# One block for the three parts of a small transformer: the layers' tiles begin at step 13 of the first stage, the closing norm joins the last layer, and one ring of four PSUM slots serves all

## The chip, the cores and the metric

The kernel runs on one core of one Trainium2 chip. The metric is the device time of one execution in microseconds (us), as the median of three runs. All arithmetic on the tensors is fp32. The engines are written by their short names: PE is TensorE (PEld its weight loads), DVE is VectorE, ACT is ScalarE, POOL is GpSimd, SP is SyncE, which here only issues DMAs.

## What is computed

The input is two sequences of 1024 tokens with 128 channels. The reference, cut to what matters:

```python
x = x + _layernorm(_L0_attn_ref(_layernorm(x, axis=-1), Wqkv, Wproj, bproj), axis=-1)
x = x + _layernorm(_L0_ffn_ref(_layernorm(x, axis=-1), ...), axis=-1)

def _L0_attn_ref(x, Wqkv, Wproj, bproj):     # 16 heads of 8, the heads of one token attend to each other
    qkv = jnp.einsum('bnm,fm->bnf', x, Wqkv).reshape(b, n, 16, 24)
    q, k, v = (qkv[..., :8], qkv[..., 8:16], qkv[..., 16:])
    attn = jax.nn.softmax(jnp.einsum('bnhd,bngd->bnhg', q, k) / 8.0, axis=-1)
    out = jnp.einsum('bnhg,bngd->bnhd', attn, v).reshape(b, n, -1)
    return jnp.einsum('bni,mi->bnm', out, Wproj) + bproj

for i in range(6):                           # inside _L0_ffn_ref
    x = attn_layer(shift_tokens(x), ...) + x  # 16 heads of 64, rotary, windows of 32 tokens looking one window back
    x = ffn_layer(shift_tokens(x), ...) + x   # layernorm, 128 -> 2*341, a * gelu(gate), 341 -> 128
```

## The kernel before

The 2048 tokens are 16 **tiles** of 128 tokens; four tiles are a **group** of 512. The program is three parts, each a block of its own with its own PSUM tensors, and a block begins when all engines have left the one before.

**The first stage** (`first_attention`) runs 23 steps. At step s PE projects tile s+1 (`project`, L396) and sums the scores of tile s with 8 accumulating matmuls (L443); DVE and POOL make the products that these sum (`scores`, L325 and L193: DVE 7 of 16 query heads, POOL 9). DVE then takes the softmax of tile s-1 (`soft`, L332 and L338, ACT's exp at L288), the numerators and the output of tile s-2 (`outputs`, L359 and L364), and the value products of tile s-1 (`values`, L345 to L352, POOL's share at L201). What belongs to groups is called side work and is in `side_steps`: the first norm 4 steps ahead, the output transposed and projected at 4g+6, the second norm at 4g+7, the third at 4g+9, the shifted copy into `xsA` at 4g+10. A norm is a mean matmul (L407), DVE's subtraction (L318), ACT's square (L246), a variance matmul (L413), ACT's Ln and Exp (L251, L253) and a product on POOL. Each side unit is a half slot of a ring of three.

**The layers** (`layers`) are 96 tiles (6 layers of 16) in one stream of 107 steps. `LATE` says how many steps after its tile's first step a kind of unit comes, and `STEP` the order on PE within a step; each engine walks the same steps. Per tile: q and k projections (L941), their squares on ACT (L716), four rotary products on DVE (`rotate`, L826 and L829), lengths (L837), POOL's `join` (L674) and `scale` (L680), transposes of q and k (L955), v (L949), scores S (L962, L970), softmax on DVE (`soft`, L844 and L849, then L856), POOL's normalisation (L685), the transpose PT (L978) and the output O (L988). Per group: W (L995, at step 7 of its first tile), mean and var (L999 and L1002, step 8), the three h units (L1006, L1007, step 9) and y (L1011, step 10). Every unit goes into one slot of a PSUM `ring` of four slots of 1024 columns. `assign_slots` walks PE's order and gives each unit the slot that has been free longest by an assumed holding time (`HOLD`, counted in units of PE's order; ties go to the lower slot). PE waits until the last reader of the slot's previous unit has drained it. Step 1, 5, 9 and 13 of a layer have h units and are called h steps here, step 0, 4, 8 and 12 norm steps.

**Tables.** POOL multiplies the rotary tables of the next layer by its scales (`tables`, L663 and L667, six instructions) behind step 7 of each layer; those of layer 0 come at the start of the block.

**The finish** (`finish`) is a norm over all four groups, the residual, the transposes back to rows and four stores.

## Time and profile before

| what | value |
|---|---|
| median of 3 runs | 1823.33 us (1821.54 to 1832.94) |
| the profiled execution | 1833.4 us, of which the span is 1831.6 us |
| PE busy | 1689.8 us, 92% |
| DVE busy | 1377.3 us, 75% |
| POOL busy | 1134.5 us, 62% |
| ACT busy | 1041.1 us, 57% |
| mean granted TensorE clock | 0.967 of full speed |
| first stage, layers, finish in the span | 0 to 182.5, 182.5 to 1812, 1812 to 1831.6 us |

A share is over the whole span. The three parts have different limits, so the views of the next-to-last section are taken by stretch. Times in rows are microseconds from the start of the span unless marked ns. The profiled execution was about 10 us slower than the median of the runs, and every sum is made against the profiled one.

### The profile page before, as it was taken

What the parts mean: (1) busy time and instruction counts of PE and PEld (TensorE: products, weight loads), DVE (VectorE), ACT (ScalarE), POOL (GpSimd) and SP (SyncE); (2) the same over time, 40 slices, a digit from 0 to 9 for tenths busy, and PEclk for the clock granted to TensorE, in tenths of its full rate; (3) what the DMA queues carried; (4) which work ended last, traced back from release to release, by engine and by line L of the source; (5) the groups of instructions that cost most, each with busy time, mean ns of one, the idle gap of its engine ahead of it and who ended that gap; (6) DMA issues with size and microseconds to landing.
All of it is one profiled execution on the core that took longest, in us unless ns stands there. A gap on an engine that the chain in (4) does not pass through costs nothing. (4 is left out here: it accounts for less than half of the span.)

```text
span 1831.6 us, 67475 instructions
## 1 busy us (share of the span) xinstructions
PE 1689.8 (92%) x30124; PEld 1045.9 (57%) x30124; DVE 1377.3 (75%) x1486; ACT 1041.1 (57%) x1357; POOL 1134.5 (62%) x578
## 2 busy tenths in 40 slices
PE   6774899999999998999999999999999999999986
PEld 4551465656555665666656565565656665666552
DVE  2972897787777877778868778778787887887832
ACT  2223565567556556556657656566756765665643
POOL 4763987565656666567656667656675665665611
PEclk9996899999999999999999999999999999999988
DMA  5000122122222112221213222213221221221210
GB/s 149 1 1 0 38 71 54 37 54 85 66 54 54 48 44 89 65 52 50 55 49 88 65 56 54 54 37 90 66 65 37 55 54 48 65 70 40 54 37 23
DMA packets 75892, 99.55 MB, mean 54 GB/s; under 512 B 22486, under 2 KB 35540, under 8 KB 75476
## 3 DMA queue, kind: packets, MB, share of 16 engines
q1 hardware_dynamic: 74916, 94.91, 19.0%
q8 instruction: 238, 3.90, 0.9%
q14 instruction: 50, 0.41, 0.1%
q10 hardware_dynamic: 688, 0.33, 0.1%
HBM read 18.64 MB, written 1.05 MB: 11 GB/s over the span
## 5 line engine op out<-in xcount | busy, mean ns | idle before, releaser
L674 POOL TENSOR_TENSOR rot<-rot 128x1024 f32<-128x1024 f32 x192 | 453.1, 2371 | 279.9 <-DVE rot L829 279.8
L680 POOL TENSOR_TENSOR rot<-rot,rsqrt 128x1024 f32<-128x1024 f32 x192 | 363.8, 1916 | 262.1 <-ACT rsqrt L725 262.1
L941 PE MATMUL ring<-w_qkv,xsA 128*128 128x512 f32 x768 | 373.2, 610 | 4.5 <-PEq L154 4.5
L716 ACT ACTIVATE squares<-ring 128x1024 f32<-128x1024 f32 x192 | 197.1, 1027 | 195.9 <-PE ring L941 195.5
L826 DVE TENSOR_TENSOR rot<-ring,rope_layer 128x1024 f32<-128x1024 f32 x192 | 234.7, 1222 | 90.2 <-ACT squares L716 77.6
L829 DVE TENSOR_TENSOR rot<-ring,rope_layer 128x1024 f32<-128x1024 f32 x192 | 233.0, 1214 | 0.0
L844 DVE TENSOR_REDUCE nmax_l<-ring 128x16 f32<-128x1024 f32 x96 | 117.2, 1220 | 154.0 <-PE ring L970 154.0
L837 DVE TENSOR_REDUCE ss<-squares 128x16 f32<-128x1024 f32 x192 | 220.4, 1189 | 0.2 <-issue 0.2
L955 PE MATMUL ring<-ident,rot 128*128 128x128 f32 x1536 | 208.6, 280 | 12.7 <-POOL rot L680 7.2
L988 PEld LDWEIGHTS ring<-pT,v_win 64*64 64x64 f32 x9216 | 194.2, 138 | 45.1 <-issue 45.1
L988 PE MATMUL ring<-pT,v_win 64*64 64x32 f32 x9216 | 206.2, 223 | 13.2 <-issue 13.2
L955 PEld LDWEIGHTS ring<-ident,rot 128*128 128x128 f32 x1536 | 175.2, 143 | 68.7 <-issue 56.4
L710 ACT ACTIVATE oT_grp<-ring 128x1024 f32<-128x1024 f32 x96 | 98.4, 1026 | 183.7 <-PE ring L988 183.6
L941 PEld LDWEIGHTS ring<-w_qkv,xsA 128*128 128x128 f32 x768 | 134.0, 192 | 120.0 <-issue 113.4
L988 PE MATMUL ring<-pT,v_tok 64*64 64x32 f32 x3072 | 192.9, 222 | 2.5 <-issue 2.5
L685 POOL TENSOR_TENSOR l_prob<-l_prob,rsum 128x1024 f32<-128x1024 f32 x96 | 182.9, 1905 | 12.5 <-DVE rsum L858 12.5
L949 PE MATMUL ring<-w_qkv,xsA 128*128 128x512 f32 x384 | 182.4, 597 | 0.3 <-ACT qT L710 0.3
L970 PE MATMUL ring<-kT,qT 64*32 64x64 f32 x12288 | 145.1, 224 | 31.8 <-issue 31.8
L995 PE MATMUL ring<-oT_grp,w_o 128*128 128x512 f32 x384 | 168.8, 592 | 0.0
L988 PEld LDWEIGHTS ring<-pT,v_tok 64*64 64x64 f32 x3072 | 164.3, 138 | 2.1 <-issue 2.1
L970 PEld LDWEIGHTS ring<-kT,qT 64*32 64x32 f32 x12288 | 140.4, 105 | 40.1 <-issue 35.1
L710 ACT ACTIVATE v_tok<-ring 128x1024 f32<-128x1024 f32 x96 | 98.0, 1021 | 91.8 <-PE ring L949 91.5
(122 smaller groups left out, 2429.5 us busy)
## 6 DMA issues: line engine op xcount, KB each, us to landing
v_win<-v_tok SPq DMA_DIRECT2D x384, 128.0 KB, 2.4
v_win<-v_tok SPq DMA_DIRECT2D x384, 64.0 KB, 2.1
w_qkv<-in_L_ffn_Wqkv SPq DMA_DIRECT2D x18, 512.0 KB, 6.5
w_o<-in_L_ffn_Wo SPq DMA_DIRECT2D x24, 128.0 KB, 3.4
w<-in_L_ffn_W SPq DMA_DIRECT2D x6, 341.0 KB
xin<-in_L_attn_x SPq DMA_DIRECT2D x4, 256.0 KB, 4.6
rope<-in_rope SPq DMA_DIRECT2D x1, 1024.0 KB, 7.1
out<-e_rows SPq DMA_DIRECT2D x4, 256.0 KB, 2.3
```

Of the source, the lines that this page charges most:

```text
L674: nc.gpsimd.tensor_tensor(rot[:, x, n % 2, :], rot[:, x, n % 2, :], rot2[:, x, :], ALU.add).then_inc(rot_ready[x], 1)
L680: nc.gpsimd.tensor_tensor(hv, hv, yv[:, x * HEADS:(x + 1) * HEADS, None].broadcast_to([P, HEADS, DH]), ALU.mult).then_inc(unit_ready[x], 1)
L685: nc.gpsimd.tensor_tensor(prob[:, n % 2], prob[:, n % 2], rs[:, n % 2, :, :, None].broadcast_to([P, NC, 2, 2 * WIN]), ALU.mult).then_inc(p ...
L710: nc.scalar.activation(out, unit(kind, n) if in_ is None else in_, ACT.Copy).then_inc(drained[slot(kind, n)], 1)
L716: nc.scalar.activation(sqr[:, x, :], unit("qk"[x], n), ACT.Square).then_inc(sq_ready[x], 1)
L826: nc.vector.tensor_tensor(heads(rot[:, x, n % 2, :]), heads(unit(kind, n)), table(0), ALU.mult).then_inc(t1_ready[x], 1)
L829: nc.vector.tensor_tensor(heads(rot2[:, x, :]), heads(unit(kind, n))[:, :, ::-1, :], table(1), ALU.mult).then_inc(drained[slot(kind, n)], 1)
L837: nc.vector.tensor_reduce(ss[:, x * HEADS:(x + 1) * HEADS], sqr[:, x, :].rearrange("p (h d) -> p h d", h=HEADS), AX.X, ALU.add).then_inc(s ...
L941: m = nc.tensor.matmul(ps[:, h * GT:(h + 1) * GT], c.xsA[:, tile_col(n):tile_col(n) + P], wt.qkv[:, layer % 2, f:f + GT], start=True, stop ...
L955: m = nc.tensor.transpose(ps[:, ch * P:(ch + 1) * P], rot[:, x, n % 2, ch * P:(ch + 1) * P], c.ident[:])
L970: m = nc.tensor.matmul(ps[32 * j:32 * j + 32, r * GT + ch * 64:r * GT + ch * 64 + 64], qT[64 * r:64 * r + 64, ch, 32 * j:32 * j + 32], kT[ ...
L988: m = nc.tensor.matmul(ps[64 * a:64 * a + 64, col:col + 32], window(n, j, r)[:, ch + a, :], pT[64 * r:64 * r + 64, ch + a, 32 * j:32 * j + ...
```

## The change

The three functions become one, `network`, with one block, and the ring of four slots holds every unit of PSUM, those of the first stage and of the finish too. One list of steps runs from -1 to 118.

- The first stage's tile s has its scores in step s. Its softmax, value products and output all come in step s+1 (before, the output came in step s+2). The q and k columns (`tq`) and the v columns with the scores (`ts`) are two units. Within a step the order on PE is the next tile's `tq`, then `ot`, `pr` and the mean units, `ts`, then the variance units, then the layers' units.
- `START = 13`: tile n of the layers has its q and k in step 13+n. Steps 13 to 16 hold work of first-stage tiles and of layer tiles, steps 15, 16, 18, 19, 20 and 22 group work of the first stage as well.
- The finish becomes the units `emean`, `evar` and `rows` of each group, one and two steps behind the group's last y. `emean` and `evar` stand between v or var and S.
- `tables` of the next layer moves from behind step 7 to behind step 13 of the layer; those of layer 0 come behind step 1 of the first stage.
- `HOLD` of var goes from 2 to 3; ACT's Ln drains the var unit, before its Exp did.
- The first stage works in buffers of the layers (w_o, w1 and w2 in one tensor `w_late`, the half of `w_qkv` and of `rope_layer` that layer 1 uses, `xsF`, the hidden buffer). So the weights w_o and the FFN's of layer 0 are loaded behind tile 4 of the layers, and w_qkv of layer 1 behind tile 8.

```diff
...
-    parts = {-4: ("mean0", "var0"), -3: ("xn",), 6: ("oT", "proj"), 7: ("mean1", "var1"), 8: ("x1",), 9: ("mean2", "var2"), 10: ("xT2",)}
-LATE = {"q": 0, "k": 0, "v": 1, "qT": 1, "kT": 1, "S": 1, "PT": 3, "O": 3, "W": 7, "mean": 8, "var": 8, "h": 9, "y": 10}
-STEP = ("q", "PT", "k", "qT", "W", "O", "kT", "mean", "y", "v", "var", "S", "h")
-HOLD = {'q': 4, 'k': 3, 'S': 2, 'var': 2, 'kT': 1, 'mean': 1, 'h2': 2, 'qT': 1, 'h1': 2, 'PT': 1}
+START = 13
+FIRST = {"tq": -1, "ts": 0, "mean0": -4, "var0": -4, "ot": 7, "pr": 7, "mean1": 8, "var1": 8, "mean2": 10, "var2": 10}
+LAYER = {"q": 0, "k": 0, "v": 1, "qT": 1, "kT": 1, "S": 1, "PT": 3, "O": 3, "W": 7, "mean": 8, "var": 8, "h": 9, "y": 10}
+END = {"emean": 11, "evar": 11, "rows": 12}
+STEP = ("tq", "ot", "pr", "mean0", "mean1", "mean2", "ts", "var0", "var2", "var1", "q", "PT", "k", "qT", "W", "O", "kT", "mean", "y", "v", "var", "emean", "rows", "evar", "S", "h")
+HOLD = {"q": 4, "k": 3, "S": 2, "var": 3, "kT": 1, "mean": 1, "h2": 2, "qT": 1, "h1": 2, "PT": 1, "tq": 1, "ts": 1}
+UNTIL = {"tq": 0, "ts": 3}
+LATE = {**FIRST, **{k: START + v for k, v in LAYER.items()}, **{k: START + (DEPTH - 1) * LT + v for k, v in END.items()}}
+LAST = START + TILES + 10
...
+def at(s, kind):
+    per = TPG if kind in GROUP_KINDS else 1
+    n, r = divmod(s - LATE[kind], per)
+    first = 1 if kind in ("mean0", "var0") else 0
+    count = (TILES if kind in LAYER else NT) if per == 1 else (GROUPS if kind in LAYER else NG)
+    return n if r == 0 and first <= n < count else None
...
+    order = [("xin", 0), ("win", 0), ("mean0", 0), ("var0", 0), ("xin", 1), ("xin", 2), ("xin", 3)]
+    begin = {}
+    for s in range(-1, LAST):
+        begin[s] = len(order)
+        for kind in STEP:
+            n = at(s, kind)
+            if n is not None:
+                order += [(f"h{ch}", n) for ch in range(len(FCH))] if kind == "h" else [(kind, n)]
+    return order, begin
...
+    free, used, where = [0] * RING, [0] * RING, {}
+    for k, (kind, n) in enumerate(ORDER):
+        s = min(range(RING), key=lambda r: (free[r], r))
+        where[kind, n] = (s, used[s])
+        until = BEGIN[n + LATE[kind] + 1] + UNTIL[kind] if kind in UNTIL else k
+        free[s], used[s] = until + 1 + HOLD.get(kind, 1), used[s] + 1
+    return where
...
+    spare = rope[:, 1, :, :, :, :].rearrange("p x k t d -> p (x k t d)")
+    sd1 = spare[:, 0:3 * GT].rearrange("p (n t) -> p n t", n=3)
+    prob1 = spare[:, 3 * GT:].rearrange("p (b h g) -> p b h g", b=2, h=H1)
+    qk_prod = [ap.rearrange("p (d h g) -> p d h g", d=D1, h=H1) for ap in (wt.qkv[:, 1, 0:D1 * H1 * H1], ffn_buf[:, 0:D1 * H1 * H1])]
+    pv_prod = [ap.rearrange("p (h d g) -> p h d g", h=H1, d=D1) for ap in (wt.late[:, 0:D1 * H1 * H1], c.xsF[:, 0:D1 * H1 * H1])]
...
+                if n == 4:
+                    sp.wait_ge(num_ready, NT - 1)
+                    wt.load_wo(sp, 0)
+                    wt.load_ffn(sp, 0)
+                if n == 8:
+                    sp.wait_ge(filled["ts"], NT)
+                    sp.wait_ge(filled["ot"], NG)
+                    for part in range(3):
...
-                    if i % LT == 7 and i // LT + 1 < DEPTH:
-                        tables(i // LT + 1)
+            for s in range(-1, LAST):
+                each(head_products, at(s, "ts"))
+                each(value_products, at(s - 1, "ts"))
+                each(normal_input, at(s - 1, "var0"))
+                each(residual, at(s - 1, "var1"))
+                each(normal_output, at(s - 1, "var2"))
+                each(lambda n: join(0, n), at(s, "q"))
+                each(lambda n: join(1, n), at(s, "k"))
+                each(normalise, at(s - 1, "S"))
+                each(lambda n: scale(0, n), at(s, "q"))
+                each(lambda n: scale(1, n), at(s, "k"))
+                each(final_scale, at(s, "evar"))
+                if s == 1:
+                    tables(0)
+                i = s - START
+                if 0 <= i < TILES and i % LT == 13 and i // LT + 1 < DEPTH:
+                    tables(i // LT + 1)
...
+            for s in range(-1, LAST):
+                each(token_exp, at(s - 1, "ts"))
+                each(copy_qk, at(s, "tq"))
+                each(token_columns, at(s, "ot"))
+                each(add_bias, at(s, "pr"))
+                each(lambda g: norm_square(0, g), at(s, "mean0"))
+                each(lambda g: norm_square(1, g), at(s, "mean1"))
+                each(copy_v, at(s, "ts"))
+                each(lambda g: norm_square(2, g), at(s, "mean2"))
+                each(lambda g: norm_rstd(0, g), at(s, "var0"))
+                each(lambda g: norm_rstd(1, g), at(s, "var1"))
+                each(lambda g: norm_rstd(2, g), at(s, "var2"))
+                each(first_shift, at(s - 1, "var2"))
...
-                for s in range(STEPS):
-                    if s < NT:
-                        scores(s)
-                    if 0 <= s - 1 < NT:
-                        soft(s - 1)
-                    if 0 <= s - 2 < NT:
-                        outputs(s - 2)
-                    if 0 <= s - 1 < NT:
-                        values(s - 1)
+            for s in range(-1, LAST):
+                each(token_soft, at(s - 1, "ts"))
+                each(head_products, at(s, "ts"))
+                each(value_products, at(s - 1, "ts"))
+                each(lambda g: centre(0, g), at(s, "mean0"))
+                each(lambda g: centre(1, g), at(s, "mean1"))
+                each(lambda g: centre(2, g), at(s, "mean2"))
+                each(token_outputs, at(s - 1, "ts"))
+                each(lambda n: rotate(0, n), at(s, "q"))
+                each(lambda n: rotate(1, n), at(s, "k"))
...
+                each(affine, at(s, "var"))
+                each(final_centre, at(s, "emean"))
+                each(soft, at(s, "S"))
+                each(gates, at(s, "h"))
+                each(final_residual, at(s, "evar"))
...
+                elif kind == "tq":
+                    pe.wait_ge(xn1_ready, n // TPG + 1)
+                    if n == 0:
+                        pe.wait_ge(wT_ready, 1)
+                    m = nc.tensor.matmul(ps[:, 0:2 * P], token_columns(n), wT[:, 0:2 * P], start=True, stop=True)
+                elif kind == "ts":
+                    nc.tensor.matmul(ps[:, GT:GT + P], token_columns(n), wT[:, 2 * P:], start=True, stop=True).then_inc(filled["tv"], 1)
+                    pe.wait_ge(qk_pool, n + 1)
+                    pe.wait_ge(*read("tq", n))
+                    for d in range(D1):
+                        m = nc.tensor.matmul(ps[:, 0:H1 * H1], c.ident[:], qk_prod[n % 2][:, d, :, :], start=(d == 0), stop=(d == D1 - 1))
...
+                elif kind == "emean":
+                    pe.wait_ge(*read("y", GROUPS - NG + n))
+                    m = nc.tensor.matmul(ps[:, 0:GT], c.ones_d[:], c.xT[:, cols(n)], start=True, stop=True)
+                elif kind == "evar":
+                    pe.wait_ge(esq_ready, n + 1)
+                    m = nc.tensor.matmul(ps[:, 0:GT], c.ones_d[:], last[:, 1, n % 2, :], start=True, stop=True)
+                elif kind == "rows":
+                    pe.wait_ge(z_ready, n + 1)
+                    m = rows_to_columns(ps, last[:, 0, n % 2, :].rearrange("p (t d) -> p t d", t=TPG))
...
-        first_attention(nc, c, x, wqkv1, wproj, bproj, wt)
-        layers(nc, c, wt)
-        finish(nc, c, out)
+        network(nc, ctx, c, wt, x, wqkv1, wproj, bproj, out)
```

The order of instructions at three places. **POOL, layer 0, the tables**: before, from the scaling of tile 6.

```order
L680 TENSOR_TENSOR rot<-rot,rsqrt 128x1024 x2
L674 TENSOR_TENSOR rot<-rot,rot2 128x1024 x2
L685 TENSOR_TENSOR l_prob<-l_prob,rsum 128x1024
L680 TENSOR_TENSOR rot<-rot,rsqrt 128x1024 x2
L663 TENSOR_TENSOR rope_layer<-rope,qk_scales 128x512
L667 TENSOR_TENSOR rope_layer<-rope,qk_scales 128x8x32 x2
L663 TENSOR_TENSOR rope_layer<-rope,qk_scales 128x512
L667 TENSOR_TENSOR rope_layer<-rope,qk_scales 128x8x32 x2
L674 TENSOR_TENSOR rot<-rot,rot2 128x1024 x2
```

After, from the scaling of tile 12:

```order
L411 TENSOR_TENSOR rot<-rot,rsqrt 128x1024 x2
L405 TENSOR_TENSOR rot<-rot,rot2 128x1024 x2
L416 TENSOR_TENSOR l_prob<-l_prob,rsum 128x1024
L411 TENSOR_TENSOR rot<-rot,rsqrt 128x1024 x2
L394 TENSOR_TENSOR rope_layer<-rope,qk_scales 128x512
L398 TENSOR_TENSOR rope_layer<-rope,qk_scales 128x8x32 x2
L394 TENSOR_TENSOR rope_layer<-rope,qk_scales 128x512
L398 TENSOR_TENSOR rope_layer<-rope,qk_scales 128x8x32 x2
L405 TENSOR_TENSOR rot<-rot,rot2 128x1024 x2
```

The six table instructions of layer 1 stood between the scaling of tile 7 and the joins of tile 8; they now stand between the scaling of tile 13 and the joins of tile 14.

**PE, from the variance unit of a norm step into the h step after it** (group 10), with the semaphores waited for. Before:

```order
L1002 MATMUL ring<-f_sd,ones_d 128x512 [waits f_sq_ready,slot2_drained]
L962 MATMUL ring<-mask,identb 32x512 [waits slot1_drained]
L962 MATMUL ring<-mask,identb 32x512 x7
L970 MATMUL ring<-kT,qT 32x64 [waits slot1_drained,slot3_drained]
L970 MATMUL ring<-kT,qT 32x64 x63
L941 MATMUL ring<-w_qkv,xsA 128x512 [waits slot3_drained]
L941 MATMUL ring<-w_qkv,xsA 128x512
L978 MATMUL ring<-ident,l_prob 128x128 [waits pnorm_ready,slot0_drained]
L978 MATMUL ring<-ident,l_prob 128x128 x7
L941 MATMUL ring<-w_qkv,xsA 128x512 [waits slot2_drained]
L941 MATMUL ring<-w_qkv,xsA 128x512
```

After:

```order
L985 MATMUL ring<-f_norm,ones_d 128x512 [waits f_sq_ready,slot2_drained]
L945 MATMUL ring<-mask,identb 32x512 [waits slot0_drained]
L945 MATMUL ring<-mask,identb 32x512 x7
L953 MATMUL ring<-kT,qT 32x64 [waits slot0_drained,slot3_drained]
L953 MATMUL ring<-kT,qT 32x64 x63
L922 MATMUL ring<-w_qkv,xsA 128x512 [waits slot3_drained]
L922 MATMUL ring<-w_qkv,xsA 128x512
L961 MATMUL ring<-ident,l_prob 128x128 [waits pnorm_ready,slot1_drained]
L961 MATMUL ring<-ident,l_prob 128x128 x7
L922 MATMUL ring<-w_qkv,xsA 128x512 [waits slot0_drained]
L922 MATMUL ring<-w_qkv,xsA 128x512
```

The k unit of the h step (the second w_qkv unit) took the slot of the variance unit; it now takes slot 0, which is the slot of the S unit just before, and waits for DVE to drain that.

**PE, the last first-stage steps with the first layer tiles** (steps 13 and 14). In the program before the layers' first unit stands behind the last unit of the first stage:

```order
L407 MATMUL side_ps<-x,ones_d 128x512 [waits side1_drained,p_x1_ready]
L413 MATMUL side_ps<-sd,ones_d 128x512 [waits side2_drained,p_sq_ready]
L154 UNCONDITIONAL_BRANCH
L919 UNCONDITIONAL_BRANCH [waits barrier_Pool_Activation_PE_DVE_SP_release]
L941 MATMUL ring<-w_qkv,xsA 128x512 [waits w_qk_loaded0]
L941 MATMUL ring<-w_qkv,xsA 128x512
L941 MATMUL ring<-w_qkv,xsA 128x512 [waits w_qk_loaded0]
L941 MATMUL ring<-w_qkv,xsA 128x512 x5
```

After:

```order
L903 MATMUL ring<-f_hidden,ident 128x256 x7
L922 MATMUL ring<-w_qkv,xsA 128x512 [waits w_qk_loaded0,xsA_ready,slot2_drained]
L922 MATMUL ring<-w_qkv,xsA 128x512
L922 MATMUL ring<-w_qkv,xsA 128x512 [waits w_qk_loaded0,slot1_drained]
L922 MATMUL ring<-w_qkv,xsA 128x512
L897 MATMUL ring<-wT,xT 128x256 [waits xn1_ready,slot0_drained]
L888 MATMUL ring<-x,ones_d 128x512 [waits x1_ready,slot1_drained]
L899 MATMUL ring<-wT,xT 128x128 [waits slot1_drained]
L903 MATMUL ring<-w_qkv,ident 128x256 [waits slot0_drained,qk_pool]
L903 MATMUL ring<-w_qkv,ident 128x256 x7
L892 MATMUL ring<-rope_layer,ones_d 128x512 [waits sq1_ready,slot2_drained]
L922 MATMUL ring<-w_qkv,xsA 128x512 [waits slot2_drained]
```

The first two w_qkv units (q and k of tile 0) stand ahead of the scores of tiles 14 and 15. The v and score unit of tile 14 (L899) waits for slot 1, which the mean unit ahead of it holds; the second q unit waits for slot 2, which the variance unit ahead of it holds.

## Rows read from the trace of the kernel before

**Rows 1.** Busy time in stretches of the span; the first row names the columns.

```profile
core 0: us, PE busy (x) PEld busy (x) DVE busy (x) ACT busy (x) POOL busy (x), PEclk, DMA share, GB/s
...
150.00:182.50 32.50, 15.39 (x19) 4.43 (x19) 4.38 (x5) 9.46 (x16) 7.27 (x7) 0.50 0.00 0
560.00:1700.00 1140.00, 1105.02 (x21205) 685.34 (x21204) 912.71 (x961) 699.65 (x894) 731.97 (x364) 0.99 0.22 58
```

**Rows 2.** DVE in time: the score products of tiles 0 and 13 (start, duration).

```profile
21.21 1.09 DVE L325 TENSOR_TENSOR qk_prod<-qkv_ps,qkv 128x896 f32<-128x896 f32 x1 [7.78 <-ACT qkv L295]
...
115.35 1.03 DVE L325 TENSOR_TENSOR qk_prod<-qkv_ps,qkv 128x896 f32<-128x896 f32 x1
```

**Rows 3.** All engines in time: one plain step of the first stage.

```profile
51.40 0.41 DVE L332 TENSOR_REDUCE nmax<-score_ps 128x16 f32<-128x256 f32 x1
...
51.71 3.72 PE L443 MATMUL score_ps<-qk_prod,ident 128*128 128x256 f32 x16 [0.76 <-POOL qk_prod L193]
...
52.19 2.28 DVE L359 TENSOR_REDUCE score_ps<-pv_prod 128x128 f32<-128x2048 f32 x1
...
52.80 2.62 POOL L201 TENSOR_TENSOR pv_prod<-prob,qkv 128x1152 f32<-128x1152 f32 x1 [1.13 <-ACT prob L288]
...
54.71 1.08 DVE L345 TENSOR_TENSOR pv_prod<-prob,qkv_ps 128x896 f32<-128x896 f32 x1
```

**Rows 4.** The same view: side work, and a score unit at the lower clock.

```profile
109.53 0.63 ACT L246 ACTIVATE sd<-xc 128x512 f32<-128x512 f32 x1 [4.08 <-DVE xc L318]
...
111.38 0.69 ACT L251 ACTIVATE sd<-side_ps,eps 128x512 f32<-128x512 f32 x1 [1.22 <-PE side_ps L413]
...
120.47 6.50 PE L443 MATMUL score_ps<-qk_prod,ident 128*128 128x256 f32 x16 [4.38 <-POOL qk_prod L193]
...
126.80 1.02 PE L407 MATMUL side_ps<-x,ones_d 128*128 128x512 f32 x2
```

**Rows 5.** Groups by line: busy us, mean ns of one, idle before.

```profile
L941 PE MATMUL ring<-w_qkv,xsA 128*128 128x512 f32 x768 | 373.2, 610 | 4.5 <-PEq L154 4.5
L716 ACT ACTIVATE squares<-ring 128x1024 f32<-128x1024 f32 x192 | 197.1, 1027 | 195.9 <-PE ring L941 195.5
L826 DVE TENSOR_TENSOR rot<-ring,rope_layer 128x1024 f32<-128x1024 f32 x192 | 234.7, 1222 | 90.2 <-ACT squares L716 77.6
...
L837 DVE TENSOR_REDUCE ss<-squares 128x16 f32<-128x1024 f32 x192 | 220.4, 1189 | 0.2 <-issue 0.2
```

**Rows 6.** DVE in time: rotary products of layer tiles 0 and 11.

```profile
187.79 1.23 DVE L826 TENSOR_TENSOR rot<-ring,rope_layer 128x1024 f32<-128x1024 f32 x1 [12.60 <-POOL rope_layer L667]
...
335.75 1.23 DVE L826 TENSOR_TENSOR rot<-ring,rope_layer 128x1024 f32<-128x1024 f32 x1 [0.49 <-ACT squares L716]
```

**Rows 7.** DVE in time: rotary products of layer 1 (steps 8, 9) and 5.

```profile
554.54 1.22 DVE L826 TENSOR_TENSOR rot<-ring,rope_layer 128x1024 f32<-128x1024 f32 x1 [0.49 <-ACT squares L716]
...
571.92 1.22 DVE L826 TENSOR_TENSOR rot<-ring,rope_layer 128x1024 f32<-128x1024 f32 x1
...
1554.42 1.23 DVE L826 TENSOR_TENSOR rot<-ring,rope_layer 128x1024 f32<-128x1024 f32 x1 [0.49 <-ACT squares L716]
```

**Rows 8.** POOL in time: the first join of the step behind an h step.

```profile
1589.80 2.38 POOL L674 TENSOR_TENSOR rot<-rot 128x1024 f32<-128x1024 f32 x1 [8.04 <-DVE rot L829]
```

**Rows 9.** All engines: softmax, k unit, first rotary product of an h step.

```profile
1567.16 1.23 DVE L849 TENSOR_TENSOR l_prob<-ring,nmax_l 128x1024 f32<-128x1024 f32 x1
...
1567.54 1.02 PE L941 MATMUL ring<-w_qkv,xsA 128*128 128x512 f32 x2
...
1568.31 1.21 DVE L826 TENSOR_TENSOR rot<-ring,rope_layer 128x1024 f32<-128x1024 f32 x1
```

**Rows 10.** All engines: last y, first store, last copy of the finish.

```profile
1810.74 0.75 DVE L893 SCALAR_TENSOR_TENSOR xT<-ring,b,xT 128x512 f32<-128x512 f32 x1 [1.22 <-PE ring L1011]
...
1821.41 7.85 SPq L1032 DMA_DIRECT2D out<-e_rows  x4
...
1828.26 0.60 ACT L1070 ACTIVATE e_rows<-fin_ps 128x512 f32<-128x512 f32 x1 [1.71 <-PE fin_ps L1045]
```

1478 lines of the change are left out of this document (660 added, 818 removed).

## The prediction, made before the changed kernel was run

> **What bounds the kernel now.** I read the stretches first [rows 1]. From 560 to 1700 us PE is busy 1105.02 of 1140 us and DVE 912.71: the layers are PE's, and whatever makes PE wait there is paid in full. From 150 to 182.5 us PE is busy 15.39 of 32.5 us at a granted clock of 0.50, DVE 4.38, POOL 7.27: chains of the last two groups with nobody else at work. The chain of waits that ended last is below 1% for every engine and tells nothing, so I went by stretches and by the order of time. The first rotary product of the layers is at 187.79 [rows 6] and the score products of first-stage tile 13, the step at which the layers may now begin, at 115.35 [rows 2]. These 72 us are what the change can reach at the front. The rest is small: the finish, from the last y at 1810.74 to the span's end at 1831.6 [rows 10], and the tables.
>
> All sums are against the profiled execution, 1833.4 us with a span of 1831.6; its median sibling took 1823.33, so a difference found here is put on 1823.33.
>
> **The first stage up to step 13.** Before, 115.35 - 21.21 = 94.1 us for thirteen steps [rows 2]. The changed step has its output in the same step as the value products, and the output waits for POOL's share. From the plain step [rows 3]: softmax from 51.40 to 52.26, the next tile's products 1.08, POOL's value products from 52.80 for 2.62, so to 55.4, then the output, 2.5 (52.19 to 54.71). That closes at 58.1, a period of 6.75 us, with DVE waiting some 0.5 for POOL. Scores of 3.72 begin behind the products and end before that. On top:
> - The tables of layer 0 now stand in POOL's queue in step 1: six products, 5.2 us, of which about 4.8 delay step 2.
> - In steps 1, 5, 9, 11 and 13 ACT does Ln and Exp (0.69 and about 0.6, [rows 4]) of the variance unit ahead of the softmax's exp: 1.45 each in 1 and 5, 2.75 in 9 where there are two, about 0.5 in 11, hidden in part by what follows.
> - `pr` of step 7 and 11 waits for ACT's copy of `ot`, and in step 8 the score unit's slot is held by a mean unit that DVE subtracts only behind its value products: 1.8 each. Mean units in 4, 10 and 12 stand ahead of the scores: 0.2 to 0.7.
> The twelve steps 1 to 12 make 12 x 6.75 = 81, plus 4.8, 5.7, 5.4 and 1.2: 98 us. The start is quicker by about 2.4, since the first transposes wait for two loads and not for all. I get the softmax of step 1 at 25.0 and the beginning of step 13 at 123.1, against 114.5 before (115.35 less 0.86).
>
> **Steps 13 to 23.** The same eleven layer steps took 335.75 - 187.79 = 148.0 us before [rows 6]. What the first stage adds to each, walked with rows 3 to 5:
> - Step 13, +7.5: softmax, products, value products and output of two first-stage tiles are 6.2 us of DVE ahead of the rotary products.
> - Step 14, +16.1: the worst. Its score unit waits for the slot of the mean unit (4.4 us into the step), the second q waits for the variance unit's Ln (10.3), then q, qT, kT and v follow each other through slot 2, each waiting for a rotary pair (2 x 1.22), a copy of about 1 or two of them. S ends near 24.5 and the step at 27.1, where tile 1 took 11.0.
> - Step 15, +10.6: PE has scores, `ot` and `pr` ahead of q, DVE 6.2 us more. Step 16, +9.4: value products, output and a subtraction (5 us of DVE), and q behind mean, subtraction, square and variance.
> - Steps 18, 20 and 22, +5.5 each: mean and variance now have no score unit between them, so PE waits for DVE's softmax to end, the subtraction and the square of 0.63, twice 1.02 for the units themselves. Step 19, +2.5 (`ot`, copy, `pr`). Steps 17 and 21, +0.3 and +0.8 (POOL's residual of 2.5).
> Sum 64. Tile 11's rotary products then come at 123.1 + 148 + 64 = 335, and I add 5 for PE at its lower level in steps 13 to 16, where it waits as it did at 116 to 120 before the 6.50 us score unit [rows 4]: 340, against 335.75. So the 72 us of overlap are used up: **+5**. The bounds: if the slot waits of steps 13 to 16 were free, DVE's own load would be left, 6.2 x 4, and the front would gain 15; if the lower clock holds through half of the sixteen score units, 8 x 2.8 (6.50 against 3.72) makes it lose 25.
>
> **The tables, -16.** Step 8 of layer 1, behind the tables, lasts from 554.54 to 571.92, 17.4 us; a norm step without them, step 4 of layer 5, from 1554.42 to 1568.31, 13.9 [rows 7, 9]. It is the same in layers 2, 3 and 4: 4 x 3.5 = 14 (in layer 0 the tables are hidden by another stall). In the step behind an h step POOL stands idle 8.04 us before its first join [rows 8], because DVE's gates and PE's h units come in between, and the tables' 5.2 us fit. The step after the tables is longer by 3.5, 2.4, 0.2 and 0.9 than its like, twice with PE at its lower level after the stall; I count 2 of these 7. Bounds -14 and -21.
>
> **The ring in the h steps, +12.** With the new hold of the variance unit, the k unit of the h step ties between two slots and takes that of the S unit just before: 20 of the 24 h steps. DVE drains S at 1567.16 + 1.23 = 1568.39; PE began the k unit at 1567.54 [rows 9]. In ten of the twenty before, k would so wait 0.93, in six not at all (a stall ahead of S had delayed PE), in four the tables confuse it. With the tables gone I take 13 x 0.93. Bounds 0 and 20 x 0.93 = 19. This is the cost that nobody hides: PE is busy 97%.
>
> The Trainium skill ("Trainium Kernel Development and Optimization", Best Practices) says that consistent bubbles can mean that PSUM ran out. Here the stretch of the layers shows no room for such a bubble before. By that rule alone the order of slots would be free, and this term 0.
>
> **The finish, +4.** The first group's chain takes 1821.41 - 1810.74 = 10.7 us to its store, the block's change of 0.5 in it, and from the last copy's end (1828.86) to the end is 2.7 [rows 10]. Alone, the last group needs 10.2 + 2.7 = 12.9 in place of 20.9: -8. But the two units of groups 0 and 1 now stand in W steps, where PE has no idle time: 2 x 1.02, and between them the subtraction and the square, 1.8, in which PE waits; with 0.65 for `rows` 4.5 each. That of group 2 puts 3 into the chain of the last group. Together +12 - 8. Bounds -4 (if PE's waits there are hidden) and +8.
>
> SP gets three more waits, each for something done two steps earlier, and loads of layer 0's w_o two steps ahead of their use: nothing.
>
> **Sum**: 5 - 16 + 12 + 4 = **+5 us**, 1828.
>
> **Rivals.**
> 1. *The overlap pays* (0.32). DVE and POOL have idle time in both parts, and my walk lines up waits that may pass each other. For it: the layers' own first steps ran at 9 to 11.4 us although every unit waits for another engine; against: four slots for seven to twelve units a step. Front -15 to -30, the rest as above or better: 1793 to 1808, middle 1802.
> 2. *The lower clock spreads* (0.24), the slower side. Place: steps 1 to 16. A score unit at 1.2 GHz is longer by 2.8 us, PE is then what DVE waits for, and q, k and v of the overlapped tiles double from 0.61 for a matmul [rows 5]. The stretch 150 to 182.5 ran at 0.50 with PE busy under half [rows 1]. From seven score units on it costs over 18 us; with ten units and three tiles' q, k, v and transposes, 28 + 10, some of it counted: 1852.
> The Trainium skill ("TensorE: Matmul & The Clock Gate", The HAM clock gate) says that the default state is throttled and that activity releases it; the 0.50 of that idle stretch agrees. It speaks against a first stage with more PE waits per step.
> 3. *The k unit's slot costs nothing* (inside the forecast): 1816.
> 4. *The layers don't begin at step 13* (0.02, in rival 2): if `xsA` or a slot came late, q of tile 0 would wait as before, and steps 13 to 23 would pass twice.
>
> **How the numbers follow.** The forecast, the front about even, has 0.44 and spans 1810 to 1841. A measurement of this kernel tells about 1% from no change, 18 us. Faster than 1805: rival 1, 0.32. Slower than 1842: rival 2, 0.24. A range that leaves out at most 2 in 10 takes the middle of both: 1793 to 1853.
>
> **What would show it.** The first `rot` product at DVE some 13 us into step 13, near 136, and tile 11's near 340; step 14 over 25 us; the steps behind tables (14 of layers 0 to 4) no longer than others; in h steps PE idle about 0.9 before the k unit, released by DVE's softmax; evar behind ACT in steps 11 and 15 of the last layer. It is wrong if tile 11's product comes before 320 or after 365, or if the layers' later steps change by other than -16 and +12.

## Result and profile after

The changed kernel took 1838.47 us (median of 9 runs, 1835.18 to 1848.97). The kernel before, run beside it, took 1831.23 (9 runs, 1821.54 to 1834.18). The ratio is 1.006, 95% interval 1.0033 to 1.0086: slower by 0.6%, or 11 us of 1833 (6 to 16), inside the 1% that was called no change. The profiled execution took 1838.47 us with a span of 1836.6, against 1833.4 and 1831.6 before: +5.0 in the span. The rows below are from these two executions.

The stretches of the kernel after; the first two answer to [rows 1], the last three are steps 13, 14 and 15 (a step is counted from the first-stage softmax in it):

```profile
core 0: us, PE busy (x) PEld busy (x) DVE busy (x) ACT busy (x) POOL busy (x), PEclk, DMA share, GB/s
150.00:182.50 32.50, 23.59 (x203) 14.39 (x203) 16.79 (x19) 10.07 (x16) 14.35 (x7) 0.83 0.09 25
560.00:1700.00 1140.00, 1110.73 (x21570) 687.57 (x21562) 902.96 (x968) 708.78 (x906) 736.52 (x370) 1.00 0.22 58
124.00:139.50 15.50, 8.16 (x29) 5.07 (x28) 13.04 (x15) 4.11 (x7) 9.72 (x5) 0.93 0.01 2
139.50:172.50 33.00, 23.12 (x192) 13.61 (x192) 16.26 (x20) 9.12 (x16) 15.72 (x9) 0.72 0.02 4
172.50:196.00 23.50, 18.20 (x186) 10.79 (x186) 17.25 (x20) 9.73 (x15) 16.03 (x9) 0.85 0.13 36
```

The once idle stretch is now full of work. But in the overlapped steps no engine is busy all the time: in step 14 PE, the busiest, works 23.12 of 33.0 us. DVE in time; L671 is the head of a first-stage softmax and marks the begin of steps 13, 14, 15 and 16, L720 the rotary product of layer tile 0, then of tile 11 and of tile 16 [rows 2, 6]:

```profile
123.89 0.41 DVE L671 TENSOR_REDUCE nmax<-ring 128x16 f32<-128x256 f32 x1
...
132.40 1.22 DVE L720 TENSOR_TENSOR rot<-ring,rope_layer 128x1024 f32<-128x1024 f32 x1 [1.33 <-ACT squares L511]
...
139.51 0.41 DVE L671 TENSOR_REDUCE nmax<-ring 128x16 f32<-128x256 f32 x1
...
172.49 0.41 DVE L671 TENSOR_REDUCE nmax<-ring 128x16 f32<-128x256 f32 x1
...
196.10 0.41 DVE L671 TENSOR_REDUCE nmax<-ring 128x16 f32<-128x256 f32 x1
...
353.75 1.21 DVE L720 TENSOR_TENSOR rot<-ring,rope_layer 128x1024 f32<-128x1024 f32 x1
...
436.97 1.22 DVE L720 TENSOR_TENSOR rot<-ring,rope_layer 128x1024 f32<-128x1024 f32 x1 [1.67 <-ACT squares L511]
```

The layers begin 55.4 us sooner (132.40 against 187.79), and at tile 11 they are 18.0 us late (353.75 against 335.75). PE in step 14:

```profile
141.44 1.22 PE L897 MATMUL ring<-wT,xT 128*128 128x256 f32 x2 [8.32 <-DVE w_qkv L665]
142.45 1.92 PE L888 MATMUL ring<-x,ones_d 128*128 128x512 f32 x2
145.14 0.80 PE L899 MATMUL ring<-wT,xT 128*128 128x128 f32 x2 [0.78 <-DVE xT L657]
146.12 6.08 PE L903 MATMUL ring<-w_qkv,ident 128*128 128x256 f32 x16 [0.19 <-POOL w_qkv L356]
152.04 1.02 PE L892 MATMUL ring<-rope_layer,ones_d 128*128 128x512 f32 x2
153.84 3.70 PE L922 MATMUL ring<-w_qkv,xsA 128*128 128x512 f32 x8 [0.78 <-ACT rope_layer L470]
159.33 1.09 PE L936 MATMUL ring<-ident,rot 128*128 128x128 f32 x8 [1.79 <-DVE rot L723]
161.54 1.97 PE L936 MATMUL ring<-ident,rot 128*128 128x128 f32 x8 [1.11 <-ACT qT L456]
```

A unit's wait for its slot is read from the releaser: the `tq` unit at 141.44 waits 8.32 us for DVE's products (L665), which drain the last `tq` and stand behind the whole rotation of tile 0; the slot of the first stage's v and score unit (L899) waits for the subtraction (L657), q's for ACT's Ln (L470), qT's for a rotary product (L723). The score unit (L903) takes 6.08 us, at 1.2 GHz in most of it; at the full clock such units take 3.62 to 3.72.

The page's group of the q and k units, which answers to L941 in [rows 5], and an h step of the last layer, as in [rows 9]:

```profile
L922 PE MATMUL ring<-w_qkv,xsA 128*128 128x512 f32 x768 | 377.0, 613 | 12.4 <-DVE l_prob L743 7.9
```

```profile
1565.70 1.23 DVE L743 TENSOR_TENSOR l_prob<-ring,nmax_l 128x1024 f32<-128x1024 f32 x1
...
1566.98 1.98 PE L922 MATMUL ring<-w_qkv,xsA 128*128 128x512 f32 x4 [0.69 <-DVE l_prob L743]
```

The k unit of the h step now waits for the softmax to drain S. The 7.9 us are 11 such waits, 0.72 on average. The last group's chain, as in [rows 10]:

```profile
1823.05 0.75 DVE L796 SCALAR_TENSOR_TENSOR xT<-ring,b,xT 128x512 f32<-128x512 f32 x1 [1.22 <-PE ring L994]
...
1833.23 0.60 ACT L456 ACTIVATE w_qkv<-ring 128x512 f32<-128x512 f32 x1 [3.40 <-PE ring L861]
```

From the last y to the end of the span are 13.6 us, before 20.9.

The whole difference, from the first rotary products of the layers, read as above:

| us | before | after | difference |
|---|---|---|---|
| start to tile 16 (layer 1) | 421.4 | 437.0 | +15.6 |
| layers 1 to 4 | 1066.2 | 1051.2 | -15.0 |
| layer 5 to the last y | 323.1 | 334.8 | +11.7 |
| last y to the end | 20.9 | 13.6 | -7.3 |

### The profile page after: what moved, and what is told of

It is laid out like the page before. It is cut to its first block, busy times and chain, and to the rows that moved or that the text cites. A ratio compares the mean times of both kernels' runs of the same rounds, so it can differ in the third digit from the quotient of the medians.

```text
span 1836.6 us, 67567 instructions
## 1 busy us (share of the span) xinstructions
PE 1693.1 (92%) x30156; PEld 1048.0 (57%) x30156; DVE 1363.9 (74%) x1488; ACT 1040.4 (57%) x1371; POOL 1131.1 (62%) x577
## 4 chain that ended last, share of the span: by engine, by line
PE 82%; DVE 6%; issue 6%; ACT 2%; POOL 2%; DMA 0%; SPq 0%; POOLq 0%; DVEq 0%; ACTq 0%
PE ring L922 17%; PE ring L971 10%; PE ring L936 10%; PE ring L978 9%; PE ring L930 9%; PE ring L953 6%; PE ring L961 4%; PE ring L989 4%; PE ring L990 3%; PE ring L994 3%; PE ring L903 2%; PE ring L945 1%; PE ring L985 1%; DVE nmax_l L738 1%; PE ring L982 1%
## 5 line engine op out<-in xcount | busy, mean ns | idle before, releaser
L922 PE MATMUL ring<-w_qkv,xsA 128*128 128x512 f32 x768 | 377.0, 613 | 12.4 <-DVE l_prob L743 7.9
L720 DVE TENSOR_TENSOR rot<-ring,rope_layer 128x1024 f32<-128x1024 f32 x192 | 234.9, 1223 | 130.3 <-ACT squares L511 130.2
L723 DVE TENSOR_TENSOR rot<-ring,rope_layer 128x1024 f32<-128x1024 f32 x192 | 233.0, 1214 | 0.0
L971 PEld LDWEIGHTS ring<-pT,v_win 64*64 64x64 f32 x9216 | 189.9, 136 | 38.4 <-issue 36.7
L971 PE MATMUL ring<-pT,v_win 64*64 64x32 f32 x9216 | 201.2, 221 | 8.0 <-issue 6.7
L971 PE MATMUL ring<-pT,v_tok 64*64 64x32 f32 x3072 | 188.4, 220 | 2.0 <-issue 2.0
L930 PE MATMUL ring<-w_qkv,xsA 128*128 128x512 f32 x384 | 185.0, 605 | 2.4 <-ACT kT L538 1.4
L978 PE MATMUL ring<-oT_grp,w_late 128*128 128x512 f32 x384 | 168.8, 592 | 0.0
L953 PE MATMUL ring<-kT,qT 64*32 64x64 f32 x12288 | 143.7, 225 | 22.2 <-issue 22.2
```

Of the source, the lines that this page charges most:

```text
L720: nc.vector.tensor_tensor(heads(rot[:, x, n % 2, :]), heads(unit(kind, n)), table(0), ALU.mult).then_inc(t1_ready[x], 1)
L723: nc.vector.tensor_tensor(heads(rot2[:, x, :]), heads(unit(kind, n))[:, :, ::-1, :], table(1), ALU.mult).then_inc(drained[slot(kind, n)], 1)
L922: m = nc.tensor.matmul(ps[:, h * GT:(h + 1) * GT], c.xsA[:, tile_col(n):tile_col(n) + P], wt.qkv[:, layer % 2, f:f + GT], start=True, stop ...
L930: m = nc.tensor.matmul(ps[:, r * GT:(r + 1) * GT], c.xsA[:, tile_col(n):tile_col(n) + P], wv[:, r, :, :], start=True, stop=True)
L953: m = nc.tensor.matmul(ps[32 * j:32 * j + 32, r * GT + ch * 64:r * GT + ch * 64 + 64], qT[64 * r:64 * r + 64, ch, 32 * j:32 * j + 32], kT[ ...
L971: m = nc.tensor.matmul(ps[64 * a:64 * a + 64, col:col + 32], window(n, j, r)[:, ch + a, :], pT[64 * r:64 * r + 64, ch + a, 32 * j:32 * j + ...
```

## Experiments

A difference between two kernels below is that of their ratios to the kernel before, times 1833 us; its interval is their two taken together (square root of the sum of squares). The table has, from each profiled execution, where tile 0, tile 11 and layer 1 begin (first rotary product), how long layers 1 to 4 last, and the span.

| kernel | tile 0 | tile 11 | layer 1 | layers 1-4 | span | ratio to before, 95% |
|---|---|---|---|---|---|---|
| before | 187.8 | 335.8 | 421.4 | 1066.2 | 1831.6 | 1 |
| after | 132.4 | 353.8 | 437.0 | 1051.2 | 1836.6 | 1.0060 (1.0033 to 1.0086) |
| e1_hold2 | 133.0 | 354.2 | 436.2 | 1048.8 | 1837.7 | 1.0017 (0.9998 to 1.0037) |
| e2_tables7 | 132.9 | 351.6 | 434.8 | 1064.8 | 1848.7 | 1.0134 (1.0108 to 1.0160) |
| e3_start17 | 159.9 | 338.9 | 425.3 | 1059.1 | 1835.5 | 0.9997 (0.9977 to 1.0017) |
| e4_start23 | 191.1 | 341.4 | 425.7 | 1053.8 | 1829.4 | 0.9985 (0.9966 to 1.0005) |
| e5_before13 | 186.0 | 333.7 | 418.8 | 1056.3 | 1819.1 | 0.9958 (0.9933 to 0.9984) |
| e6_late17 | 159.7 | 325.9 | 410.3 | 1048.2 | 1807.4 | 0.9900 (0.9870 to 0.9931) |
| e7_warm | 142.6 | 353.5 | 437.9 | 1064.5 | 1853.0 | 1.0134 (1.0092 to 1.0177) |
| e8_spread17 | 155.5 | 334.7 | 419.3 | 1051.4 | 1818.3 | 0.9952 (0.9927 to 0.9976) |
| e9_finish12 | 132.6 | 351.8 | 435.0 | 1060.1 | 1839.2 | 1.0036 (1.0015 to 1.0057) |
| e10_best17 | 151.5 | 316.5 | 400.0 | 1048.1 | 1789.7 | 0.9813 (0.9788 to 0.9838) |
| e11_late13 | 132.7 | 331.1 | 414.5 | 1052.7 | 1815.0 | 0.9940 (0.9916 to 0.9964) |
| e12_best16 | 150.2 | 315.2 | 398.5 | 1051.4 | 1792.9 | 0.9802 (0.9776 to 0.9829) |

Layers 1 to 4 scatter by some 10 us between kernels that are alike there (1051.2, 1059.1, 1060.1); the front does not. Part of the scatter is idle time of PE in which it waits for nothing that the profile shows; it is called an issue gap here, and the last section is about it. So the four layers are split into PE's busy time, its waits for another engine, and its issue gaps:

| us in layers 1 to 4 | PE busy | PE waits | issue gaps | sum |
|---|---|---|---|---|
| before | 1032.9 | 5.6 | 27.7 | 1066.2 |
| after | 1024.2 | 5.7 | 21.3 | 1051.2 |
| e1_hold2 | 1021.7 | 0.0 | 27.0 | 1048.8 |
| e2_tables7 | 1026.8 | 10.1 | 27.9 | 1064.8 |
| e5_before13 | 1027.2 | 0.0 | 29.1 | 1056.3 |
| e7_warm | 1030.0 | 6.7 | 27.8 | 1064.5 |

The work of PE is the same in all six; it is busy for longer where its granted clock was low for longer (before 27 us of the four layers, after 7).

**e1_hold2, the ring term.**

```diff
-"S": 2, "var": 3,
+"S": 2, "var": 2,
```

> The changed kernel with the hold of the variance unit back at 2. In 20 of the 24 h steps the k unit then takes the slot of the variance unit and no longer that of the S unit just ahead of it. By the ring term of the prediction the h steps shorten from 17.8 to 16.8 us (in the kernel before they are 16.8), and the time falls by 12 to 20 us, to some 1820. The rival, that the wait is hidden by what follows (PE would stand before the q or S unit instead), expects h steps that shorten and norm or y steps that lengthen by as much: no change of the time within 3 us.

1835.6 us, 8 us (plus or minus 6) below the changed kernel. The h steps without an issue gap are 16.8 us again, and the group's row has no wait for the softmax left:

```profile
L922 PE MATMUL ring<-w_qkv,xsA 128*128 128x512 f32 x768 | 375.2, 611 | 4.8 <-issue 3.7
```

So the wait is paid, at about its idle time of 7.9 us. Layers 1 to 4 of the one trace are only 2.4 us shorter, but by the split above PE's waits fall by 5.7 and its busy time by 2.6, 8.3 together, and 5.7 us more of issue gaps hide that. Expected were 12 to 20. The Trainium skill ("Trainium Kernel Development and Optimization", Best Practices) says that consistent bubbles can mean that SBUF or PSUM ran out. The trace agrees in that these bubbles, 11 of 0.72 us, are waits for a PSUM slot; but the amount of PSUM is the same in both kernels, and only the order in which units take it opened them.

**e2_tables7 and e5_before13, the tables term.**

```diff
-                if 0 <= i < TILES and i % LT == 13 and i // LT + 1 < DEPTH:
+                if 0 <= i < TILES and i % LT == (7 if i >= LT else 13) and i // LT + 1 < DEPTH:
```

> The changed kernel with the tables of layers 2 to 5 back behind step 7 of the layer ahead (those of layer 1 stay behind step 13 of layer 0, since their buffer is still in use). By the tables term, step 8 of layers 1 to 4 goes from about 14.4 (mean of the four) to 17.4 us, and the time rises by 12 to 16 us. The rival, that the long step 8 of the kernel before came of its slots and not of POOL's queue, expects step 8 unchanged and the time within 3 us.

It rose by 13.6 us (plus or minus 7). Layers 1 to 4 rose by 13.6 too, but that agreement is chance: 6.6 of it are issue gaps, and waits (4.4) and busy time (2.5) give 6.9. Step 8 of layers 1 to 3 took 17.4, 17.4 and 16.5 us against 14.3, 16.4 and 15.7; in layer 4 it stayed at 13.9, so the tables cost nothing to be seen there.

```diff
 # in the kernel before
-                    if i % LT == 7 and i // LT + 1 < DEPTH:
+                    if i % LT == 13 and i // LT + 1 < DEPTH:
```

> The kernel before with one edit: the tables of the next layer behind step 13 and no longer behind step 7 of each layer. By the tables term of the prediction, step 8 of layers 1 to 4 falls from 17.4 us to about 14 and no later step grows by more than 0.5: the time falls by 14 us (bounds 14 and 21), to 0.992 of the kernel before. The tables in the changed kernel put back behind step 7 (step 8 at 18.9, 17.4, 16.5 and 17.3 by the stretches that followed, against 14.0 to 16.4 without) support some 6 to 13 us only, since steps 8 without tables were not 13.9 in every layer. The rival, that another work of POOL or a slot then ends the same step late, expects under 5 us.

It fell by 8 us (plus or minus 5), step 8 of layers 1 to 4 from 17.4 or 17.5 to 13.9, 13.9, 14.7 and 16.2, and the four layers by 9.9: waits by 5.6, busy time by 5.7, with 1.4 more of issue gaps. Both directions agree: the move is worth 8 to 14 us by the times, and 7 to 11 by the two traces with issue gaps set aside. The lower figure in this expectation, 6 to 13 us, is the better one: in layers 3 and 4 the step has other causes besides.

**e3_start17 and e4_start23, does the overlap pay?**

```diff
-START = 13
+START = 17        # e4_start23: 23
```

> The changed kernel with START = 17: no step holds the scores or the softmax of a first-stage tile and a tile of the layers. If overlapping steps 13 to 16 costs more than it hides, as the front term says (steps 14 and 15 took 33.0 and 23.6 us), then steps 13 to 16 take about 7, 7, 7 and 9 us, the first rotary product comes near 160 in place of 132.4, tile 11's near 327 in place of 353.7, and the time falls by 20 to 30 us. The rival, that the overlap does pay and the late tile 11 has another cause (the group work of steps 18 to 22), expects the four steps' 28 us to be lost: tile 11 at 360 or later and a slower kernel.

> The changed kernel with START = 23: no overlap at all, the layers begin where the first stage has ended, as in the kernel before but within one block. By the front term the steps cost what they do alone: first rotary product near 183, the eleven steps after it 148 us as before, tile 11 near 331, and the time falls by 15 to 25 us against the changed kernel. If START = 17 gives more, the overlap of the group work alone (steps 18 to 22) pays; if the two are even, no overlap pays here. The rival (overlap pays throughout) expects a kernel that is slower by 20 us or more.

They fell by 12 and 14 us (plus or minus 6 each). Beginning four or ten steps later costs nothing. With START = 23 the layers' first eleven steps took 150.3 us, as alone before (148.0). But tile 0 came at 191.1, not 183, and with START = 17 tile 11 at 338.9, not 327: in both places the rows show PE waiting. PE's lines in the stretch from 159 to 339 us with START = 17, the one of the variance units of the first stage:

```profile
L892 PE MATMUL ring<-rope_layer,ones_d 128*128 128x512 f32 x6 | 6.1, 1127 | 15.3 <-ACT rope_layer L465 15.3
```

15.3 us idle before six matmuls, for ACT's square, and behind them q. And with START = 23 the last two groups' chains run one unit at a time, at 1.2 GHz (2.04 us for a unit that takes 1.02 elsewhere):

```profile
159.96 2.04 PE L888 MATMUL ring<-x,ones_d 128*128 128x512 f32 x2 [4.21 <-POOL x L374]
162.04 0.69 DVE L657 TENSOR_TENSOR xT<-x,ring 128x512 f32<-128x512 f32 x1 [5.99 <-PE ring L888]
...
163.53 2.05 PE L892 MATMUL ring<-rope_layer,ones_d 128*128 128x512 f32 x2 [1.53 <-ACT rope_layer L465]
```

```profile
155.00:186.00 31.00, 15.95 (x20) 4.97 (x20) 3.08 (x5) 8.15 (x13) 6.31 (x5) 0.50 0.00 0
```

The granted clock is 0.50 for 31 us in which PE is half idle. This agrees with the Trainium skill ("TensorE: Matmul & The Clock Gate", The HAM clock gate), by which the throttled level is the default.

**e6_late17, the group norms placed as the layers' own.** In `STEP` var1 and var2 go behind v and var, pr behind q; ACT's order follows (`add_bias` behind the square of q, `norm_rstd` of the second and third norm behind `values`).

```diff
-STEP = ("tq", "ot", "pr", "mean0", "mean1", "mean2", "ts", "var0", "var2", "var1", "q", "PT", ... "v", "var", "emean", ...)
+STEP = ("tq", "ot", "mean0", "mean1", "mean2", "ts", "var0", "q", "pr", "PT", ... "v", "var", "var2", "var1", "emean", ...)
```

> START = 17, and in the steps that hold a tile of the layers the second and third norm of the first stage stand as the layers' own norms do: the variance unit behind v (ACT's Ln and Exp behind the copy of v), and pr behind q. Against START = 17 alone (steps 17 to 21 took 14.0, 15.2, 18.6, 11.8 and 21.7 us, where the tiles of the layers alone took 9.3, 11.0, 11.4, 11.4 and 11.4): if what the overlap costs there is PE waiting in order for mean, subtraction, square and variance, these steps shrink by 4 to 6 us in each of the four with side units, tile 11 comes near 320 in place of 338.9 and the time falls by 15 to 20 us. The rival, that DVE's and ACT's load or the slots set these steps, expects under 5 us.

1812.19 us, 18 (plus or minus 7) below START = 17 alone. Tile 11 came at 325.9, 13.0 sooner, a little less than the 15.3 us of idle time, of which nothing is left. The edit moves ACT's Ln, Exp and bias along with PE's units, so the two queues are not told apart. From rotary product to rotary product, the intervals that begin at tiles 0, 2 and 4 went from 14.0, 18.6 and 21.7 us to 9.4, 13.7 and 15.4 (alone 9.3, 11.4, 11.4); the one at tile 1, in which pr stands, grew from 15.2 to 17.1.

**e11_late13, the same with START = 13.**

> START = 13 as in the changed kernel, with the side units late (variance behind v, pr behind q) and nothing else. It tells where the steps 14 (33.0 us) and 15 (23.6 us) come from. If PE standing in order before mean, subtraction, square and variance ahead of q is the larger part, step 14 shrinks by 5 us or more, steps 18, 20 and 22 by 4 to 6 each, and tile 11 comes at 335 or before: some 1820. If it is the chain of slots among scores, q, k, v and DVE's order, step 14 stays within 3 us and only the later steps gain: tile 11 near 342 and 1826.

1821.87 us, 22 (plus or minus 7) below the changed kernel; tile 11 at 331.05. Step 14 went from 33.0 to 29.5 (the softmax units at 139.84 and 169.33), step 15 stayed at 23.7. So the order of the side units is the larger part of the front's loss. In step 14 itself it is the smaller part, 3.5 us; the second hypothesis puts the rest down to the chain of slots and DVE's order. That fits the rows of step 14 above, but no run changed a slot there, so it is not shown. With side units late, four steps of overlapped tiles still lose 5 us to START = 17.

**e7_warm, the lower clock.**

```diff
                 elif kind == "ts":
+                    for _ in range(2 if n else 0):
+                        nc.tensor.matmul(ps[:, 0:3 * P], c.ones_d[:], wT[:], start=True, stop=True)
```

and the same two lines ahead of the wait of var0, var1 and var2.

> The changed kernel (START = 13) with two more matmuls of 128x384 ahead of the wait of every score unit and every variance unit of the first stage, in the unit's own slot and overwritten by it: some 44 x 0.65 us of work that is thrown away, in time in which PE waits. If PE at its lower clock is what made steps 14 and 15 longer than forecast (score unit of step 14 6.08 us in place of 3.7, v 3.48 in place of 1.8), the granted clock of 139.5 to 196 us rises from 0.72 and 0.85 to over 0.9, these two steps shrink by 6 to 9 us together and tile 11 comes near 345 in place of 353.7. The rival, that the chain of slots sets them whatever PE's clock, expects the score unit at 3.7 us but the steps within 2 us of 33.0 and 23.6, or longer by the added work.

Steps 13, 14 and 15 of this kernel:

```profile
131.20:149.70 18.50, 11.26 (x39) 6.65 (x37) 13.15 (x15) 4.22 (x7) 9.69 (x5) 0.95 0.00 0
149.70:179.80 30.10, 20.38 (x200) 11.97 (x200) 16.27 (x20) 9.12 (x16) 15.74 (x9) 0.92 0.02 5
179.80:204.00 24.20, 19.10 (x194) 11.57 (x194) 17.58 (x21) 9.95 (x15) 15.68 (x9) 0.93 0.16 43
```

```profile
156.97 3.62 PE L907 MATMUL ring<-w_qkv,ident 128*128 128x256 f32 x16
```

The clock rose to 0.92 and the score unit fell from 6.08 to 3.62 us, but step 14 lost only 2.9 us, and the three steps together took 72.5 (131.25 to 203.71) where they took 72.2. Its own cost hides part of the gain, so this bounds the clock's price in step 14 from below, at 2.9 us; the two steps shrank by less than 3 us and not by the 6 to 9 of the expectation. Over the front the thrown-away work gives back what it costs: tile 0 comes 10.2 us later, and tile 11 at 353.5 against 353.8. The eleven steps between take 210.9 us against 221.4; 5.3 of these 10.5 us are in the interval at tile 9, in which the changed kernel has an issue gap. The kernel is slower as a whole (13.6 us, plus or minus 9), but in its trace 13.3 us of that are in layers 1 to 4, where nothing is thrown away: 6.5 of issue gaps, 5.7 of busy time and 1.0 of waits. Why these differ is not known.

**e8_spread17, layer 0's tables one product in each of steps 1 to 6** (START = 17).

```diff
-                if s == 1:
-                    tables(0)
+                if 1 <= s <= 6:
+                    tables(0, [s - 1])     # the s-th of the six products
```

> START = 17, and the six products of layer 0's tables one behind each of steps 1 to 6 instead of all behind step 1. POOL has 1.8 us free in a plain step of 6.6 (2.16 and 2.62 us of products), and one product of the tables takes 0.7 to 1.27. If the tables cost their 5 us because they stand in POOL's queue in a row (the scores of step 2 to 3 are 11.9 us apart where others are 6.6 to 8.5), step 13's score products come near 119.5 in place of 124.77 and the time falls by 5 us against START = 17. The rival, that each product delays the step in which it stands by its own length because POOL's products for the next scores come behind it, expects no gain.

Tile 0 came 4.4 us sooner than with START = 17 alone, and the time fell by 8 us (plus or minus 6). POOL does the same work in both, so the cost was its order and not its load.

**e9_finish12, the closing norm in the norm steps.** DVE's `final_centre` and ACT's `final_square` follow the layers' own, and `final_rows` goes ahead of the gelus, since the h units wait for its slot.

```diff
-END = {"emean": 11, "evar": 11, "rows": 12}
+END = {"emean": 12, "evar": 12, "rows": 13}
```

> The changed kernel with the closing norm one step later: emean, evar and rows of groups 0 to 2 stand in the norm steps of the last layer (emean right behind the layers' own mean, evar behind var), in all engines' orders, and no longer in the W steps. By the finish term, the two W steps 11 and 15 of the last layer (22.4 and 19.0 or so, against 18.6 alone) lose 4.5 each and the step with group 2's units 3; the norm steps, in which PE waits for subtraction and square anyway, gain about 2 each for the units' own time. The last group is unchanged, since behind its y nothing else is left. Together the time falls by 4 to 6 us, to 1833. The rival, that the closing norm's units are paid wherever they stand, expects no change within 2 us.

4 us less, plus or minus 6: by the time alone not told from nothing. In the trace step 12 goes from 14.1 to 18.1, so the units are not hidden in a norm step either; step 13 goes from 19.1 to 17.0, and the stretch from tile 95 to the last y from 86.8 to 82.0. Step 11 stays at 22.2 (22.4 before the edit), for another reason: an issue gap and a k unit at the lower clock behind it,

```profile
1690.11 0.41 PE L953 MATMUL ring<-kT,qT 64*32 64x64 f32 x20 [1.67 <-issue]
1690.46 3.62 PE L922 MATMUL ring<-w_qkv,xsA 128*128 128x512 f32 x4
```

and without them it takes 18.6, as in the last two kernels. From layer 5's first rotary product to the last y, the three kernels with this edit take 328.7 to 331.2 us, the eight with the units in the W steps (3, 7, 11 and 15 of a layer; e7 left out) 334.2 to 338.9, and the kernel before and e5, which have none there, 323.1 and 323.7. So weaving the closing norm in costs 11 to 15 us where it was put and 5 to 8 in the norm steps: the edit gives some 6.

**e10_best17 and e12_best16**, e6 with e8, e1 and e9, and START = 17 or 16.

> All edits that gave something, together: START = 17, the group norms of the first stage placed as the layers' own and pr behind q, layer 0's tables spread over steps 1 to 6, the hold of var at 2, the closing norm in the norm steps. If their gains add up: 1812 for START = 17 with the late side units, 8 less for the spread tables, 3 to 8 less for the hold, 4 less for the closing norm: 1795, a ratio of 0.980 to the kernel before. The rival, that the gains share their waits (the spread tables and the late side units both shorten what the later one waits for), expects 1805 or more.

> The fastest kernel so far with START = 16 in place of 17: the softmax, value products and output of the last first-stage tile now share a step with tile 0 of the layers, and nothing else of the tiles is overlapped. With START = 13 and the same side units tile 11 came at 331.1, with START = 17 at 326.0: four steps of overlap of tiles cost 5 us net. If that cost is even over the steps, START = 16 is 1 us slower than 17 (1800); if it is the two score units' slots and PE's order (steps 13 to 15), START = 16 has only the gain, some 3 us for DVE's idle time in the first layer step: 1796. Over 1805 would say that one tile's softmax ahead of the rotary products already costs a whole step.

1798.99 and 1797.66 us: 1.9% and 2.0% below the kernel before, faster than both, and the gains add up within the noise (1795 expected, 1805 or more by the rival). The two are not told apart (difference 2 us, interval 7). With START = 17:

```profile
151.50 1.23 DVE L722 TENSOR_TENSOR rot<-ring,rope_layer 128x1024 f32<-128x1024 f32 x1 [3.36 <-ACT squares L513]
...
316.46 1.23 DVE L722 TENSOR_TENSOR rot<-ring,rope_layer 128x1024 f32<-128x1024 f32 x1 [0.49 <-ACT squares L513]
```

## Why the prediction was right, and where only its sum was

The forecast was no change, +5 us; the span grew by 5.0. That the two agree to the digit is luck. The runs themselves give +11 (6 to 16), and between the two profiled executions layers 1 to 4 have 6.4 us fewer issue gaps after, which nothing in the change aimed at. The terms were less good than the sum: the front and the tables came out worse than forecast, the ring better. With the front at +15.6, the tables at -8 to -14, the ring at +8 and the finish at +4 the sum is +14 to +20, and the measured interval reaches its lower part.

- **First stage up to step 13: right.** Step 13 began at 123.89, forecast 123.1. The 5 us of the tables of layer 0 are confirmed by e8.
- **Steps 13 to 23: right in mechanism, too small.** Forecast were +5 at tile 11, measured +18.0. Tile 0 came at 132.4, 3.6 sooner than the 136 of the forecast; the eleven steps then took 221.4, not 204. Some 5 us of this are a slip in the sum: it sets 148 us, which run from rotary product to rotary product, on the begin of step 13, though it puts tile 0's product 13 us into that step and counts only 7.5 of them. With them it would have been 345, and the forecast +10 in all. The walk had step 14 at 27.1 us, measured 33.0, step 15 at 22 and 23.6. From rotary product to rotary product, where the interval that begins at tile k shows the cost of step 14 + k, step 14 cost 15.2 us in place of 16.1, step 15 15.8 in place of 10.6, step 16 11.8 in place of 9.4, the steps with a side norm 7.6, 7.8 and 8.0 in place of 5.5, step 21 4.2 less than forecast, and step 23, which I had at nothing, was 6.9 longer; an issue gap of 2.3 us stands in it. The 5 us that I put on the clock are in the size of what e7 shows (2.9 in step 14 at least; 10.5 over the eleven steps, 5.2 without the one with the issue gap). What the walk did not ask is how much of this is order and not load: e11 took 22.7 us off tile 11 by moving pr and the variance units of two norms.
- **Tables, -16: right in mechanism, too large.** It is 8 to 14 (e5, e2), where the bounds were 14 and 21. I had read the long step 8 of all four layers as the tables' alone. The step that now holds them, 14, is 14.0 us in all of layers 1 to 4, as forecast.
- **Ring, +12: right in mechanism, too large.** e1 gives 8. I counted 13 waits of 0.93; there are 11 of 0.72 on average.
- **Finish, +4: right.** 7.3 gained behind the last y (forecast 8), 11.7 lost ahead of it (forecast 12). With e9, some 6 us of the loss are the place among the W steps, and 5 to 8 stay in the norm steps.
- **Rivals.** That the overlap pays failed for this order of units, and holds for another: e6 against e4 is 16 us (plus or minus 7) for beginning six steps earlier. The lower clock did spread, but cost less than the rival said: the granted clock of steps 14 and 15 fell to 0.72 and 0.85, and seven of the sixteen score units (those of steps 2, 4, 6, 8, 10, 14 and 15) took 4.37 to 6.08 us. That is 10.7 us more in all and 1.5 for each, where the rival had 2.8 for each and over 18 in all; and up to step 13 the forecast of 123.1 held with five of them in it. The k unit's slot is not free (e1). The layers did begin at step 13 (tile 0 at 132.40).
